# A scaled by the norms of Wq and Wk, x loaded ahead of the weights, and a reordered opening of a masked attention layer

**Trace summary.** One profiled execution on the slowest core, in us unless ns is written; L12 is line 12 of the kernel. 1 busy time (PEld: TensorE's weight loads), 2 busy tenths in 40 slices (PEclk: granted clock), 3 DMA queues, 4 the chain that ended last, 5 costly groups with the idle time before them and its releaser, 6 DMA issues.

```text
span 732.5 us, 12426 instructions
## 1 busy us (share of the span) xinstructions
PE 724.6 (99%) x4038; PEld 399.7 (55%) x4038; DVE 280.6 (38%) x646; ACT 474.2 (65%) x621; POOL 283.0 (39%) x152
## 2 busy tenths in 40 slices
PE   8999999999999999999999999999999999999998
PEld 6776555555455555555555554555555555555456
DVE  4886342233433223333322334322233332223551
ACT  4886948666657775566686666577665667866660
POOL 1562624433334443234444333344432344443320
PEclk9999999999999999999999999999999999999999
DMA  7212979466766665467764666666655677666593
GB/s 247 84 65 40 181 156 174 112 133 144 144 143 142 130 134 128 111 143 158 158 117 111 136 135 141 148 133 134 134 129 115 143 158 153 113 116 138 105 177 70
DMA packets 289241, 97.61 MB, mean 133 GB/s; under 512 B 272064, under 2 KB 285120, under 8 KB 289216
## 3 DMA queue, kind: packets, MB, share of 16 engines
q1 hardware_dynamic: 288944, 97.03, 63.2%
q10 hardware_dynamic: 272, 0.26, 0.1%
HBM read 25.95 MB, written 4.19 MB: 41 GB/s over the span
## 4 chain that ended last, share of the span: by engine, by line
PE 94%; DVE 2%; ACT 2%; POOL 1%; issue 1%; DVEq 0%; POOLq 0%
PE score_ps L900 42%; PE acc_ps L949 29%; PE acc_ps L950 15%; PE g_ps L893 2%; PE acc_ps L930 1%; PE score_ps L910 1%; PE score_ps L974 1%; POOL vv L388 1%; POOL edge_bias L376 1%; ACT pT L430 1%; PE acc_ps L947 0%; PE acc_ps L946 0%; DVE score L657 0%; DVE stats L598 0%; DVE vv L639 0%
## 5 line engine op out<-in xcount | busy, mean ns | idle before, releaser
L382 POOL TENSOR_TENSOR p_lo<-score,p_hi 128x1024 f16<-128x1024 f32 x120 | 256.0, 2134 | 377.8 <-ACT p_hi L494 377.1
L949 PE MATMUL acc_ps<-vv,pT 128*128 128x512 f16 x992 | 324.0, 379 | 0.0
L487 ACT ACTIVATE score<-score,exp_bias,a_norm 128x1024 f32<-128x1024 f32 x128 | 157.4, 1230 | 188.2 <-DVE exp_bias L683 185.8
L950 PE MATMUL acc_ps<-vv,pT 128*128 128x256 f16 x1024 | 279.1, 273 | 0.0
L949 PEld LDWEIGHTS acc_ps<-vv,pT 128*128 128x128 f16 x992 | 97.1, 98 | 117.1
L657 DVE CUSTOM_DVE_ANT_0 score<-score_ps,edge_bias 128x1024 f32<-128x1024 f32 (+1 forms) x32 | 38.1, 1190 | 299.8 <-PE score_ps L900 231.1
L657 DVE CUSTOM_DVE_ANT_0 score<-score_ps,edge_bias,row_max 128x1024 f32<-128x1024 f32 (+1 forms) x104 | 125.7, 1211 | 62.4 <-PE score_ps L900 51.8
L900 PE MATMUL score_ps<-hT_hi,gT_hi 128*128 128x512 f16 x480 | 142.8, 379 | 0.1
L900 PE MATMUL score_ps<-hT_hi,gT_lo 128*128 128x512 f16 x480 | 142.8, 379 | 0.0
L900 PE MATMUL score_ps<-hT_lo,gT_hi 128*128 128x512 f16 x480 | 142.8, 379 | 0.0
L494 ACT ACTIVATE p_hi<-score 128x1024 f16<-128x1024 f32 x128 | 135.3, 1057 | 11.5 <-ACT score L487 8.9
(11 more groups left out here) (104 smaller groups left out, 355.5 us busy)
## 6 DMA issues: line engine op xcount, KB each, us to landing
edges<-in_adjT SPq DMA_DIRECT2D x32, 512.0 KB, 3.6
x_res<-in_x SPq DMA_DIRECT2D x32, 128.0 KB, 2.1
out<-y SPq DMA_DIRECT2D x32, 128.0 KB, 2.1
pT<-in_x SPq DMA_DIRECT2D x7, 512.0 KB, 7.5
pT<-p_hi SPq DMA_TRANSPOSE x128, 3.3
pT<-p_lo SPq DMA_TRANSPOSE x128, 3.3
pT<-in_x SPq DMA_DIRECT2D x2, 256.0 KB, 4.2
p_hi<-in_Wk ACTq DMA_DIRECT2D x1, 256.0 KB, 3.7
```

What stands on the lines that cost most here:

```text
L382: pool.tensor_tensor(piece(p_lo, g), piece(score(i, par), g), piece(p_hi, g), ALU.subtract).then_inc(lo_ready, 1)
L487: act.activation(piece(score(i, par), g), piece(score(i, par), g), ACT.Exp, bias=exp_bias[:, par:par + 1], scale=a_norm[:, 0:1], accum_out ...
L949: pe.matmul(acc(par), pT[:, par, 0, c, :], vv[:, c, :], start=(c == 0), stop=False)
L950: last = pe.matmul(acc(par)[:, 0:D], pT[:, par, 1, c, :], vv[:, c, 0:D], start=False, stop=(c == CHUNKS - 1))
```

**Starting point.**

- Time, median of 3 runs (range): 734.06 us (733.42 to 734.42)
- The profiled execution's own time: 734.28 us
- Its span in the profile: 732.5 us
- TensorE busy: 724.6 us (99%)
- ScalarE busy: 474.2 us (65%)
- GpSimd busy: 283.0 us (39%)
- VectorE busy: 280.6 us (38%)
- Granted TensorE clock: 1.0 over the span

**Task.**

```python
# x (4096, 256) f32, adj (4096, 4096) bool with about 0.4% true, Wq, Wk, Wv (256, 256) f32
h = jnp.maximum(_layernorm(x, axis=-1), 0.0)      # (h - mean) / sqrt(var + 1e-5), no gain or bias
q, k, v = h @ Wq.T, h @ Wk.T, h @ Wv.T
mask = adj.T
scores = jnp.where(mask, q @ k.T, -1e30)
attn = jnp.where(mask, jax.nn.softmax(scores, axis=1), 0.0)
out = x + attn @ v
```

**Modification.**

- A's norm: before, the root of the sum of squares of A, over 1024. After, the root of the product of the sums of squares of Wq and Wk, over 2048; ScalarE squares the two weights as they land, and the sums are spread over the partitions by one matmul with a constant of 1/2048 placed between A's halves. A's own sum of squares, which came behind A, is gone.
- Loads: x starts first on the SyncE queue, and Wq moves to the ScalarE queue ahead of Wk.
- Warm-up matmuls: 10 to 7 ahead of A, 10 to 3 ahead of the transposes of x.
- The first half of g starts on a_hi and hT_hi, with waits for a_lo and hT_lo between its passes; the second half of g moves behind the first scores.
- Group 1 of x: two of its four chunks are normalised by VectorE instead of ScalarE. VectorE's statistics are cut into halves, hT_lo of group 1 goes ahead of the reciprocals of group 2, and the first masks go behind them. GpSimd's first edge biases wait for VectorE's two chunks, and the load of ScalarE's Exp table comes one group later.

The diff, cut to its core:

```diff
...
@@ -60,8 +61,8 @@
     BATCH_AT = {0: 2, 1: 3, 2: 4, 3: 5, 4: 6}
-    BUSY_BEFORE_WEIGHTS = 10
-    BUSY_BEFORE_G = 10
+    BUSY_BEFORE_WEIGHTS = 7
+    BUSY_BEFORE_G = 3
     HALF = 2
@@ -91,8 +92,9 @@
 
-        wq, wk, wv, squares = (p_hi[:, 1024 * i:1024 * (i + 1)].bitcast(F32)
-                               .rearrange("p (k d) -> p k d", k=KC) for i in range(4))
+        wq, wk, wv = (p_hi[:, 1024 * i:1024 * (i + 1)].bitcast(F32)
+                      .rearrange("p (k d) -> p k d", k=KC) for i in range(3))
+        squares = [score_bufs[2][:, 512 * i:512 * (i + 1)].rearrange("p (k d) -> p k d", k=KC) for i in range(3)]
 
...
@@ -339,7 +348,6 @@
 
-            sp.dma_start(wq[:, :, :], Wq.rearrange("(c p) d -> p c d", p=P)).then_inc(wq_loaded, 16)
             for first, loaded in ((0, x_half_loaded), (HALF, x_loaded[0])):
@@ -362,6 +370,7 @@
             pool.memset(ones[:, :], 1.0)
+            pool.memset(scaled_ones[:, :], 1.0 / WEIGHT_SCALE)
             pool.memset(quarter_eps[:, :], LN_EPS / 4)
@@ -393,6 +402,7 @@
 
+            pool.wait_ge(xn_dve_ready, XG + HALF)
             for g in range(PIECES):
@@ -439,16 +449,22 @@
 
+            act.dma_start(wq[:, :, :], Wq.rearrange("(c p) d -> p c d", p=P)).then_inc(wq_loaded, 16)
             act.dma_start(wk[:, :, :], Wk.rearrange("(c p) d -> p c d", p=P)).then_inc(wk_loaded, 16)
...
             act.wait_ge(consts_ready, 1)
+            for n, (w, loaded) in enumerate(((wq, wq_loaded), (wk, wk_loaded))):
+                act.wait_ge(loaded, 16)
+                act.activation(squares[n], w[:, :, :], ACT.Square, accum_out=w_sumsq[:, n:n + 1]).then_inc(squared, 1)
             batch_std(0)
+            act.wait_ge(totals_ready, 1)
+            act.activation(w_total[:, :], total_ps[:, 1:2], ACT.Copy).then_inc(w_total_ready, 1)
+            act.wait_ge(w_total_ready, 1)
+            act.activation(a_norm[:, :], total_ps[:, 0:1], ACT.Sqrt, bias=squares_floor[:, 0:1],
+                           scale=w_total[:, 0:1]).then_inc(a_norm_ready, 1)
+            act.wait_ge(wv_loaded, 16)
+            act.activation(squares[2][:, 0, :], wv[:, 0, :], ACT.Square, accum_out=wv_sumsq[:, 0:1])
             act.wait_ge(a_ps_ready, 1)
-            act.activation(squares[:, :, :].rearrange("p k d -> p (k d)"), a_ps[:, :], ACT.Square,
-                           accum_out=a_sumsq[:, 0:1]).then_inc(a_sumsq_ready, 1)
-            act.wait_ge(a_total_ready, 1)
-            act.activation(a_norm[:, :], total_ps[:, 0:1], ACT.Sqrt, bias=squares_floor[:, 0:1],
-                           scale=OPERAND_SCALE ** -2).then_inc(a_norm_ready, 1)
             act.wait_ge(inv_a_ready, 1)
@@ -456,11 +472,9 @@
                 act.activation(hT_hi[:, :, cols], xT_half(half), ACT.Relu).then_inc(hT_hi_ready, 1)
-            act.wait_ge(wv_loaded, 16)
-            act.wait_ge(a_sumsq_ready, 1)
-            for k in range(KC):
-                last = act.activation(squares[:, k, :], wv[:, k, :], ACT.Square, accum_out=wv_sumsq[:, k:k + 1])
-            last.then_inc(wv_sumsq_ready, 1)
+                if half == 0:
+                    act.activation(squares[2][:, 1, :], wv[:, 1, :], ACT.Square, accum_out=wv_sumsq[:, 1:2]
+                                   ).then_inc(wv_sumsq_ready, 1)
             act.wait_ge(wv_sumsq_ready, 1)
...
@@ -550,10 +564,9 @@
             last.then_inc(wv_scaled, 1)
+            batch_std(1)
+            normalise(1, 0, HALF)
             split_first_g_hi(1)
-            batch_std(1)
-            normalise(1)
-            batch_std(2)
             act.wait_ge(wvT_ready, 1)
@@ -564,10 +577,12 @@
                     batch_std(BATCH_AT[g])
-                if g == 4:
+                if g == 5:
                     act.preload_act_table(ACT.Exp)
...
                     group_hT_hi(g + 1)
+                if g == 0:
+                    batch_std(2)
                 if g < XGROUPS - 2:
@@ -587,16 +602,17 @@
 
-            def chunk_stats(g):
+            def chunk_stats(g, first=0, end=XG):
                 if g == 0:
...
                     dve.wait_ge(x_loaded[g], 16)
-                for c in range(g * XG, (g + 1) * XG):
+                for c in range(g * XG + first, g * XG + end):
                     if c == HALF:
...
                     last = dve.bn_stats(stats[:, c, :], x_in[:, c, :])
-                last.then_inc(stats_ready, 1)
+                if end == XG:
+                    last.then_inc(stats_ready, 1)
 
...
@@ -783,12 +799,11 @@
             dve.wait_ge(rstd_ready, 1)
-            normalise_chunk(0)
-            normalise_chunk(1)
-            dve.wait_ge(a_norm_ready, 1)
-            dve.reciprocal(inv_a_norm[:, :], a_norm[:, :]).then_inc(inv_a_ready, 1)
-            normalise_chunk(2)
-            normalise_chunk(3)
+            for c in range(XG):
+                normalise_chunk(c)
+                if c == 0:
+                    dve.wait_ge(a_norm_ready, 1)
+                    dve.reciprocal(inv_a_norm[:, :], a_norm[:, :]).then_inc(inv_a_ready, 1)
             dve.wait_ge(inv_a_ready, 1)
@@ -796,21 +811,27 @@
             half_hT_lo(1, hT_ready)
-            chunk_stats(1)
+            chunk_stats(1, 0, HALF)
             dve.wait_ge(wv_norm_ready, 1)
...
             split_first_g_lo(0)
+            chunk_stats(1, HALF, XG)
             mean_and_var(1)
...
             batch_rstd(1)
-            group_stats(2)
-            mask_early(0, 0)
+            dve.wait_ge(rstd_ready, 2)
+            normalise_chunk(XG + HALF)
+            normalise_chunk(XG + HALF + 1)
+            chunk_stats(2, 0, HALF)
+            split_first_g_lo(1)
             dve.wait_ge(wvT_hi_ready, 1)
...
                               wvT_hi[:, :, :].rearrange("p k d -> p (k d)"), ALU.subtract).then_inc(wv_ready, 1)
+            chunk_stats(2, HALF, XG)
+            mean_and_var(2)
+            group_hT_lo(1)
             batch_rstd(2)
-            group_hT_lo(1)
-            split_first_g_lo(1)
+            mask_early(0, 0)
             mask_early(0, 1)
@@ -849,7 +870,9 @@
                 pe.wait_ge(hT_ready, g)
-                pe.wait_ge(xn_ready, g * XG)
+                pe.wait_ge(xn_ready, g * XG - HALF)
+                if g == 1:
+                    pe.wait_ge(xn_dve_ready, XG + HALF)
                 for k in range(KC):
@@ -873,15 +896,19 @@
 
-            G_PASSES = [(a, h, k) for a, h in ((a_hi, hT_hi), (a_hi, hT_lo), (a_lo, hT_hi)) for k in range(KC)]
+            G_PASSES = [(a, h, k) for a, h in ((a_hi, hT_hi), (a_lo, hT_hi), (a_hi, hT_lo)) for k in range(KC)]
             S_PASSES = [(g, h, k) for g, h in ((gT_hi, hT_hi), (gT_hi, hT_lo), (gT_lo, hT_hi)) for k in range(KC)]
...
 
-                for m in range(KC):
-                    for i, (a, h, k) in enumerate(G_PASSES):
-                        last = pe.matmul(first_g_ps[:, n * BANK + m * 2 * P:n * BANK + (m + 1) * 2 * P],
+                for i, (a, h, k) in enumerate(G_PASSES):
+                    if n == 0 and i == KC:
+                        pe.wait_ge(a_ready, 1)
+                    if n == 0 and i == 2 * KC:
+                        pe.wait_ge(hT_half_ready, 1)
+                    for m in range(KC):
+                        last = pe.matmul(first_g_half(n)[:, m, :],
                                          a[:, k, m * P:(m + 1) * P], h[:, k, n * 2 * P:(n + 1) * 2 * P],
@@ -979,22 +1006,23 @@
                                      start=(k == 0), stop=(k == KC - 1))
+                if m == 0:
+                    pe.wait_ge(squared, 2)
+                    pe.matmul(total_ps[:, 0:2], scaled_ones[:, :], w_sumsq[:, 0:2], start=True, stop=True
+                              ).then_inc(totals_ready, 1)
             last.then_inc(a_ps_ready, 1)
-            pe.wait_ge(a_sumsq_ready, 1)
-            pe.matmul(total_ps[:, 0:1], ones[:, :], a_sumsq[:, 0:1], start=True, stop=True).then_inc(a_total_ready, 1)
             for _ in range(BUSY_BEFORE_G):
...
 
-            pe.wait_ge(a_ready, 1)
-            pe.wait_ge(hT_half_ready, 1)
+            pe.wait_ge(a_hi_ready, 1)
+            pe.wait_ge(hT_hi_ready, 1)
             project_first_g(0)
             pe.wait_ge(hT_ready, 1)
-            project_first_g(1)
-
             pe.wait_ge(g_hi_ready, 1)
...
                 early_scores(0, i, [(gT_hi, hT_hi), (gT_hi, hT_lo)], [(gT_lo, hT_hi)], g_ready)
+            project_first_g(1)
             turn_wv()
```

More of the change, by code:

```diff
@@ L41 @@
 OPERAND_SCALE = 1024.0
+WEIGHT_SCALE = 2048.0
 SQUARES_FLOOR = 1e-36
@@ L104, in attention_layer @@
         ones = sb("ones", [P, P], F32)
+        scaled_ones = sb("scaled_ones", [P, P], F32)
         norm_diag = sb("norm_diag", [P, KC, P], F32)
@@ L107, in attention_layer @@
         wv_sumsq = sb("wv_sumsq", [P, KC], F32)
-        a_sumsq = sb("a_sumsq", [P, 1], F32)
+        w_sumsq = sb("w_sumsq", [P, 2], F32)
+        w_total = sb("w_total", [P, 1], F32)
         squares_floor = sb("squares_floor", [P, 1], F32)
@@ L161, in attention_layer @@
         a_ps_ready = sem("a_ps_ready")
```

(9 more changed lines are left out.)

**After the run.** The kernel needs nearly the same time, 0.19% less.

| | before | after |
|---|---|---|
| Time, median of 22 runs each | 733.64 us | 732.78 us |
| Range | 733.17 to 734.42 us | 730.92 to 733.93 us |
| Span of the profiled execution | 732.5 us | 731.6 us |
| Its own time | 734.28 us | 733.40 us |
| TensorE busy | 724.6 us | 723.5 us |

The ratio of the times is 0.9981, with a 95% interval of 0.9974 to 0.9987: about 1.4 us less (0.19% of 733.64). The medians lie 0.86 us apart, the means 1.33 us (733.72 and 732.39). Median and mean differ because the changed kernel's 22 times form two clusters with nothing between them: a quicker one of eight, from 730.92 to 731.09 us, with a median of 731.03, and a slower one of fourteen, from 732.48 to 733.93 us, with a median of 733.27. The kernel before has no such gap. The profiled execution belongs to the slower cluster.

A forecast was written before the change was run, and what follows sets the result against it. The prediction took TensorE, busy once the first value projection begins, to set the end. A 3.0 us earlier start, cut to 1.7 to 2.5 by a later stall, gave 734.06 less 2.3, or 731.8 us, range 729.9 to 733.6.

The forecast's parts named there:

- the sum: Whole kernel: 734.06 us less a gain of 2.3 gives 731.8 us.
- the way to the other side: Opening: TensorE stays at its slower rate through A and the first projection, about 1.5 us lost; time about 734.3 us.
- the stall at the second value projection: Group 2: later VectorE reciprocals delay ScalarE's normalisation and value reads; about 1 us, doubled if TensorE stays slow.
- The chain up to the first projection: Opening: projection starts on a_hi and hT_hi near 10.3 us, ends near 12.1 instead of 15.5.
- the rounded g: Scores after the first projection: they wait for g, which its second half used to cover; 0.6 us lost.
- the group-1 transposes: Behind the scores: with two of four chunks normalised on VectorE, these are no longer late.
- The warm-up matmuls ahead of the transposes: Opening: ten of them took 2.48 us and held the transposes back; seven are cut.
- from there ... the gain stays: After the second value projection: the period is TensorE's own, so the remaining 1.7 to 2.5 us is kept.
- x half a microsecond sooner: Loads in the opening: the change brings x some half a microsecond sooner.
- The first value projection: End of the opening: starts near 19.2 us instead of 22.26, a gain of 3.0.

**Why the prediction was right in direction and range, and too large in size.**

- **What was predicted:** 731.8 us, 2.3 us less than before, in a range of 729.9 to 733.6. Measured were 732.78 us, 0.86 us less by the medians and 1.4 us less by the ratio of 0.9981 (0.9974 to 0.9987). The value lies in the range, the gain is 0.4 to 0.6 of the forecast. A gain of over 0.2% had been given a chance of 0.77; the ratio says 0.19%, just short of it. No execution took 731.8 us: the forecast lies in the gap between two clusters of times, and that their median lies in the range is in part luck.
- **The main cause of the outcome:** most of the gain comes from the seven warm-up matmuls cut ahead of the transposes of x (1.6 us when cut alone in the kernel before), and most of what is missing from it is lost to a pause of TensorE in front of A. The changed opening wins 2.6 us in eight of 22 executions (median 731.03 against 733.64 us) and 0.4 us in the other fourteen (733.27). In the fourteen, TensorE makes A at the lower of its two rates (one of them was profiled; for the others this is inferred from their times). With x ahead of the weights and only seven warm-up matmuls, TensorE stands idle for 1.1 us until Wk lands. In the profiled execution A's two halves then took 2.05 us each; in the profile of a kernel that differs only in a later order of VectorE, with the same pause and the same start of A at 6.16 us, they took 1.10 and 1.11. Either removal of the pause ended the slower cluster, in five executions of each: ten matmuls ahead of A gave 731.15 us (731.12 to 731.78), Wq ahead of x again, still with seven, gave 731.27 us (731.23 to 731.44). The mean of the 22 executions is 732.39 us, so the chance of the lower rate costs 1.4 us on average against the quicker cluster, and 1.1 to 1.2 us against the two kernels without the pause, which were not measured beside it.
- **The step that failed:** the sum has no term for A at the lower rate; the prediction saw this danger but put it aside as the way to the other side, "about 1.5 us lost", with chances of 0.17 and 0.06 for everything under a gain of 0.2%. It was the likelier case, 14 of 22. It costs 2.2 us, the distance between the clusters, and not 1.5, because the matmuls behind A and the start of the transposes (11.31 us against 8.85) move with it. What the prediction added to it, that the stall at the second value projection doubles, did not come: that stall was 0.66 us in the profiles at either rate, so even the slower cluster stayed under the kernel before by 0.4 us instead of coming out near the 734.3 named for it.
- **The chain up to the first projection**, forecast to start near 10.3 us and to end near 12.1, was right in its start at the upper rate, 10.27, and 0.4 us too late in its end, 11.7. At the lower rate it started at 12.69. The scores behind it then waited 0.78 us for the rounded g, forecast at 0.6, and the group-1 transposes no longer waited for x, as forecast (before, 0.61 us).
- **The warm-up matmuls ahead of the transposes** were named as what held these back. That was right: cutting them in the kernel before alone gave 1.6 us (732.32 against 733.92), and putting them back in the changed kernel with ten ahead of A cost 1.8 us (732.91 against 731.15). So the cut alone gives as much as the whole change does with its pause. All the rest of the change, the norm from Wq and Wk, x first, the halves of g, the moved normalisation, was worth 0.7 to 0.9 us (0.9988, 0.9979 to 0.9997). The prediction didn't divide the gain in this way. The norm does shorten its own path: with ten matmuls ahead of A, a_hi started at 9.20 us, right behind A's end at 9.16, where in the kernel before it started 1.7 us behind it (10.24 against 8.56). But as long as the transposes stand behind the warm-up matmuls, a shorter path to a_hi has nowhere to go.
- **What the sum left out in the change's favour:** "from there ... the gain stays" was too low. Two small stalls of the kernel before, 0.28 us in front of a value projection at 53 us and 0.24 us at 75 us, are still there with the seven matmuls cut alone, and gone in the profiles of the changed order. These 0.5 us are a good part of the 0.7 to 0.9. Which of its edits removed them is not shown.
- **x half a microsecond sooner:** it came 0.7 to 0.9 us sooner (the statistics start at 4.21 and 5.63 us, before at 5.11 and 6.36), but with Wq loaded ahead of x again the time was only about 0.2 us above the quicker cluster (731.27 against 731.03), and the price of x first was the late Wk. The prediction counted the first and not the second.
- **The first value projection**, forecast near 19.2, started at 19.45 with ten matmuls ahead of A, at 18.67 with seven and A at the upper rate, and at 21.10 with A at the lower one.
- **The stall at the second value projection** was forecast at about 1 us, from ScalarE's normalisation waiting for reciprocals that VectorE makes later. It was there, with 0.66 us of idle time. That projection was forecast at 26.5 to 26.7 and started at 26.43 with ten matmuls ahead of A. With VectorE's reciprocals of group 2 put back in front of hT_lo of group 1, as before the change, the time fell by 0.5 us (730.64 against 731.15), and not by the 0.7 that the place itself shows (25.71 against 26.43): the next group gave 0.3 back, since the same VectorE work then came later there.

The Trainium skill, "TensorE: Matmul & The Clock Gate", "What's actually happening", says that the number of matmuls at the lower rate changes from run to run of one kernel, with where the hardware's monitor stands when the kernel starts. By that rule which cluster an execution falls into is chance, and this case agrees: in two kernels with one and the same opening, and with the same starts to 0.01 us, A took 2.05 and 2.05 us in one execution and 1.10 and 1.11 in the other.

What was not tried: the norm alone, and the order of the halves of g alone. How the 0.7 to 0.9 us divide between them stays open.

**What to carry to other kernels.**

In an opening of a few microseconds, a shorter chain only pays where TensorE is free to take its result: look first for filler work that stands in its queue, and size it by the profile of the new order. A load that is moved back can cost more through the rate at which TensorE then works (2.2 us here) than through the wait itself (1.1 us), so keep TensorE busy right up to the first real matmul until the durations show the upper rate. Try the cheapest edit of a large change alone: here it gave as much as the whole. Look at all the times before trusting a median: two clusters 2.2 us apart mean that one profile tells only half of the story.

**What the runs showed of the hardware.**

- The rate of TensorE rises at a different time after the start in different executions. Twenty warm-up records ahead of A took 4.64 us in three profiles, 4.04 and 3.85 us in two others; 4.64 is 0.23 us a record, against 0.12 for the same record a few microseconds later in the kernel before (2.48 us for twenty).
- After seven warm-up matmuls at the lower rate (3.36 and 3.35 us for fourteen records) and a pause of 1.1 us, A ran at either rate: 4.1 us or 2.2 us for its eight records, with A started at 6.16 us both times.
- The granted clock reads 1.00 in the windows of these openings, also where a record lasts twice as long. The Trainium skill, "TensorE: Matmul & The Clock Gate", "Seeing it yourself", warns that the traced events of this clock have been seen to be unreliable. This case agrees: 2.05 us for four records against 1.10 us, both under a clock column of 1.00.
